# Routing tokens to experts on the chip: two experts for every token, the others in tiles of rows sorted by expert through DRAM

## The chip, the cores and the metric

One core of a Trainium2 chip runs the whole computation as one program with hand-written queues: each engine (TensorE or PE, VectorE or DVE, ScalarE or ACT, GpSimd or POOL, SyncE or SP) has its own instruction list, and semaphores join them. The metric is the device time of one execution in microseconds (us).

## The reference, cut to what matters

A (4, 128, 16, 16) input passes a convolutional linear attention, a token attention, and a mixture of experts: 1024 tokens of 128 channels, 8 experts, hidden width 384, the two best experts for each token.

```python
gate_logits = xf @ gate_w.T
weights, indices = jax.lax.top_k(gate_logits, TOP_K)
weights = jax.nn.softmax(weights, axis=-1)
combine = zeros((N, E)).at[arange(N)[:, None], indices].add(weights)
out = zeros_like(xf)
for e in range(E):
    h = silu(xf @ w1[e].T) * (xf @ w3[e].T)
    y = h @ w2[e].T
    out = out + combine[:, e:e + 1] * y
return out.reshape(B, T, D)
```

The expert layer's input is the normalized token (`_ln_t(t)`), and its result is added to `t`.

## The kernel before

Up to about 80 us the program does the convolutional part and the token attention. The depthwise taps of the queries run on DVE (L655), those of keys and values as 800 small matmuls on PE. Then two halves of 512 tokens (`hf`) pass the two attentions in turn, through short matmuls, copies on ACT and small DVE operations; `statistics`, `rsqrt` (POOL, L302) and `norm1`/`norm2` are the layer norms. POOL also computes the low parts of the first two experts' weights in this time (`low`, L296).

The expert part multiplies in fp32r with each operand split into a high part and a low rest, so that one product is three matmuls: high by high, low by high, high by low. It is channel-major: weights stand still in the array, 512 tokens stream. A step `k` of the 48 is one expert, one half and one third of the hidden width: `first(k)` issues 6 matmuls of 512 columns into two banks, ACT takes the SiLU (L484), DVE multiplies (`hidden`, L727), ACT rounds to the high part (L488), DVE subtracts for the low one (`low_hidden`, L732), and `second(k)` issues 3 matmuls of 512 columns. All 8 experts run on all tokens. On PE the order is written out: `first(k + 3)` stands ahead of `second(k)`. After each expert and half, DVE multiplies by the routing weights (`weigh`, L740) and POOL adds to the sum (`add_up`, L311). The routing weights go through DRAM once (`comb_d`) so that each can be spread over 128 partitions. The low and high parts of the weights are made two experts ahead, on POOL and ACT. The result leaves channel-major in two stores (L282, L284).

Matmuls are recorded at one helper line (L779), transposes at L790.

Of the kernel before, what the change touches and what calls it, by code (L numbers as in the profile page):

```python
# [6 lines left out]
F32R = mybir.dt.float32r  # L7
ALU = mybir.AluOpType
# [6 lines left out]
P = 128  # L15
# [30 lines left out]
STEPS = NH * HC  # L46
LAG = 3
WARM = 3
RING = 4
ALL = E * STEPS  # L50
HEAD = 2 * STEPS


C_ID, C_M8, C_M16, C_TIE = 0, C, C + VW0 // 2, C + VW0 // 2 + VW1 // 2
C_END = C_TIE + E * E

# [6 lines left out]
def build(nc, x, w_qkv, dw_kv, pw_kv, dw_q, pw_q, w_proj, a_qkv, a_out, a_b, gate_w, experts, consts, out):  # L63
    ctx = ExitStack()
    with ctx:
# [18 lines left out]
        exp_sb = sb("exp_sb", [P, E, WCOLS])  # L84
# [3 lines left out]
        tie = con[:, C_TIE:C_TIE + E * E]  # L88

# [4 lines left out]
        k0T = sb("k0T", [P, NT, C])  # L94
        v0T = sb("v0T", [P, NT, HEADS0, COL0])
        k1T = sb("k1T", [P, NT, C])
        v1T = sb("v1T", [P, NT, HEADS0, COL0])
# [24 lines left out]
        ghi = sb("ghi", [P, E], F32R)  # L122
        glo = sb("glo", [P, E], F32R)
        logitT = sb("logitT", [E, TOK])
        logit = sb("logit", [P, NT, E])
        rank = sb("rank", [P, NT, E])
        lmax = sb("lmax", [P, NT])
        lsub = sb("lsub", [P, NT, E])
        lsecond = sb("lsecond", [P, NT])
        psel = sb("psel", [P, NT, E])  # L130
        chosen = sb("chosen", [P, NT, E])
        margin = sb("margin", [P, NT, E])
        tanhs = sb("tanhs", [P, NT, E])
        comb = sb("comb", [P, E, NT])
        combT = sb("combT", [NT * E, P])
        comb_d = nc.dram_tensor("comb_d", (E, NT, P), F32, kind="Internal").ap()
        whi = sb("whi", [P, 2, WCOLS], F32R)
        wlo = sb("wlo", [P, 2, WCOLS], F32R)
        yc = sb("yc", [P, NH, BANK])
# [8 lines left out]
        acc = sb("acc", [P, NH, BANK])  # L148
        hhi, hlo = (sb(n, [P, RING, BANK], F32R) for n in ("hhi", "hlo"))
# [10 lines left out]
        t2, oT = place(dacc, 0, **tiles), place(in_q0, 1)  # L160
        sil = place(in_att0T, 0, "p (s c) -> p s c", s=2)
        hid = in_q0.rearrange("p (s c) -> p s c", s=RING)

        cb = att0
# [11 lines left out]
        def pairs(first, n=2):  # L176
# [6 lines left out]
        s_x = [sem(f"x_loaded_{hf}") for hf in range(NH)]  # L183
        s_wexp = [sem(f"experts_loaded_{u}") for u in range(2)]
# [10 lines left out]
        s_bhi, s_brow, s_ghi, s_glo = (sem(n) for n in (  # L195
            "bias_rounded", "bias_rows_step", "gate_hi_ready", "gate_lo_ready"))
# [8 lines left out]
        s_tp2, s_xhi, s_xlo, s_tpa, s_acc0 = (sem(n) for n in (  # L205
            "xf_transposed", "xhi_ready", "xlo_ready", "t2_transposed", "acc_set"))
        s_gT, s_gTc, s_gate, s_route, s_lsub, s_ldiff, s_margin, s_tanh, s_comb, s_tpc, s_combT, s_combd = (
            sem(n) for n in (
                "logits_channel_major", "logits_copied", "gate_ready", "routing_step", "logits_shifted",
                "logit_differences", "margin_ready", "tanh_ready", "comb_ready", "comb_transposed", "combT_ready",  # L210
                "comb_stored"))
        s_whi, s_wlo, s_h, s_sil, s_hid, s_hhi, s_hlo, s_y, s_yc, s_acc, s_last = (sem(n) for n in (
            "whi_ready", "wlo_ready", "h_ready", "silu_ready", "hid_ready", "hhi_ready", "hlo_ready", "y_ready",
            "y_scaled", "acc_added", "last_half_added"))
        s_cb = [sem(f"weights_spread_{u}") for u in range(2)]

        def f32(ap):
            return ap.bitcast(F32)

        def halves(t, hf):  # L220
            return t[:, hf * TH:(hf + 1) * TH, :]
# [22 lines left out]
        def work(k):  # L244

            if k < HEAD:
                return (k // HC) % 2, k // STEPS, k % HC
# [888 lines left out]
```

## Time and profile before

| | us |
|---|---|
| median of 3 runs | 192.53 (191.86 to 193.34) |
| the profiled execution | 192.28 |
| its span | 190.5 |
| PE busy | 178.7 |
| DVE busy | 149.9 |
| ACT busy | 89.7 |
| POOL busy | 62.4 |

Times in the trace count from the start of the span. A line of a timeline or of the chain begins with its start and its length in us. A group of instructions gives its count (x), busy time and mean length, and the idle time in front of it with what ended it. fp32 matmuls appear as two records each, with two weight loads (PEld).

### The profile page before, as it was taken

The numbers are of one execution on the slowest core, as the hardware profiler recorded it, in microseconds if no ns is written. First come the engines' busy times: TensorE is split into PE (matmuls) and PEld (weight loads), VectorE is DVE, ScalarE is ACT, GpSimd is POOL, SyncE is SP. The second block draws the span as 40 slices with busy tenths as digits, with TensorE's granted clock in tenths as the row PEclk, the third lists the DMA queues.
The fourth block names the chain that finished last, engine by engine and source line by source line (L and its number), as shares of the span: only waits on it lengthen the run. The fifth ranks groups of instructions, "written<-read, shape, count | busy, mean of one in ns | idle before, by whom it ended". The sixth has DMA issues, their size and how long they took to land.

```text
span 190.5 us, 3887 instructions
## 1 busy us (share of the span) xinstructions
PE 178.7 (94%) x1647; PEld 134.2 (70%) x1647; DVE 149.9 (79%) x245; ACT 89.7 (47%) x163; POOL 62.4 (33%) x48
## 2 busy tenths in 40 slices
PE   7979899996999997899999999999999999999990
PEld 4436556674889766678687888788888888888860
DVE  0799999997549677667578887967787897887984
ACT  4170090002522528347646676556755756564550
POOL 8000048004702200120021369434255543752222
PEclk9999999999999999999999999999999999999996
DMA  5999000000000000000000333300030300200202
GB/s 190 284 426 387 11 3 3 3 3 3 0 5 0 0 3 0 0 2 0 3 0 0 104 123 98 127 0 0 0 110 3 98 12 0 110 0 18 97 0 110
DMA packets 3557, 11.14 MB, mean 58 GB/s; under 512 B 914, under 2 KB 1748, under 8 KB 3284
## 3 DMA queue, kind: packets, MB, share of 16 engines
q1 hardware_dynamic: 3252, 10.44, 15.1%
q10 hardware_dynamic: 288, 0.46, 0.7%
q8 instruction: 13, 0.21, 0.5%
q14 instruction: 4, 0.03, 0.0%
HBM read 10.34 MB, written 0.56 MB: 57 GB/s over the span
## 4 chain that ended last, share of the span: by engine, by line
PE 64%; DVE 25%; POOL 3%; issue 3%; DMA 2%; ACT 1%; DVEq 0%; POOLq 0%
PE ps L779 60%; DVE dacc L655 17%; PE ps L790 3%; POOL acc L311 3%; DMA wqkv_sb<-w_qkv_d 2%; DVE yc L740 1%; DVE q L727 1%; PE ps L862 1%; DVE hlo L732 1%; DVE qpad L542 1%; ACT att0T L484 1%; DVE acc L774 1%; DVE tn L586 1%; POOL rstd L302 1%; DVE bn L567 0%
## 5 line engine op out<-in xcount | busy, mean ns | idle before, releaser
L727 DVE TENSOR_TENSOR q<-ps,att0T 128x512 f32<-128x512 f32 x48 | 33.1, 689 | 17.6 <-ACT att0T L484 17.4
L484 ACT ACTIVATE att0T<-ps 128x512 f32<-128x512 f32 x48 | 28.7, 598 | 37.4 <-PE ps L779 37.3
L732 DVE TENSOR_TENSOR hlo<-q,hhi 128x512 fp32r<-128x512 f32 x48 | 41.9, 872 | 0.1
L779 PE MATMUL ps<-xhi,whi 128*128 128x512 f32 x96 | 38.2, 398 | 0.2 <-DVE q L727 0.2
L779 PE MATMUL ps<-xhi,wlo 128*128 128x512 f32 x96 | 37.9, 395 | 0.0
L779 PE MATMUL ps<-xlo,whi 128*128 128x512 f32 x96 | 37.7, 393 | 0.0
L296 POOL TENSOR_TENSOR wlo<-exp_sb,whi 128x768 fp32r<-128x768 f32 (+1 forms) x16 | 26.6, 1670 | 25.3 <-DVE dacc L655 12.9
L655 DVE SCALAR_TENSOR_TENSOR dacc<-qpad,dwq_sb,dacc 128x1120 f32<-128x1120 f32 x24 | 34.2, 1426 | 0.8
L311 POOL TENSOR_TENSOR acc<-acc,yc 128x512 f32<-128x512 f32 x15 | 20.4, 1362 | 36.5 <-DVE yc L740 36.5
L779 PE MATMUL ps<-img,cw 32*32 32x512 f32 x800 | 28.6, 608 | 1.6 <-DVE img L647 1.0
L488 ACT CAST hhi<-q 128x512 fp32r<-128x512 f32 x48 | 29.5, 614 | 1.1 <-DVE q L727 1.0
L779 PEld LDWEIGHTS ps<-img,cw 32*32 32x32 f32 x800 | 16.6, 103 | 11.9 <-issue 6.8
L779 PEld LDWEIGHTS ps<-xhi,whi 128*128 128x128 f32 x96 | 18.0, 188 | 4.8 <-POOL wlo L296 0.6
L779 PEld LDWEIGHTS ps<-xhi,wlo 128*128 128x128 f32 x96 | 18.0, 188 | 4.2
L779 PEld LDWEIGHTS ps<-xlo,whi 128*128 128x128 f32 x96 | 18.0, 188 | 4.1
L779 PE MATMUL ps<-hlo,whi 128*128 128x512 f32 x48 | 19.1, 399 | 0.1
L779 PE MATMUL ps<-hhi,whi 128*128 128x512 f32 x48 | 19.1, 398 | 0.0
L779 PE MATMUL ps<-hhi,wlo 128*128 128x512 f32 x48 | 18.9, 393 | 0.0
L302 POOL TENSOR_TENSOR rstd<-vare,mhalf 128x4 f32<-128x4 f32 x4 | 4.4, 1106 | 30.3 <-DVE vare L574 30.3
L740 DVE TENSOR_TENSOR yc<-ps,att 128x512 f32<-128x512 f32 x16 | 10.9, 684 | 1.3 <-POOL acc L311 1.3
L779 PEld LDWEIGHTS ps<-hlo,whi 128*128 128x128 f32 x48 | 9.0, 188 | 2.6 <-DVE hlo L732 0.8
L779 PEld LDWEIGHTS ps<-hhi,whi 128*128 128x128 f32 x48 | 9.0, 188 | 2.4 <-ACT hhi L488 0.2
(133 smaller groups left out, 190.7 us busy)
## 6 DMA issues: line engine op xcount, KB each, us to landing
exp_sb<-experts_d SPq DMA_DIRECT2D x2, 2304.0 KB, 11.8
att<-comb_d SPq DMA_DIRECT2D x8, 512.0 KB, 3.6
out_d<-acc SPq DMA_DIRECT2D x2, 256.0 KB, 2.1
x_sb<-x_d SPq DMA_DIRECT2D x1, 256.0 KB, 3.3
x_sb<-x_d ACTq DMA_DIRECT2D x1, 256.0 KB, 3.8
wqkv_sb<-w_qkv_d ACTq DMA_DIRECT2D x1, 192.0 KB, 3.5
aqkv_sb<-a_qkv_d SPq DMA_DIRECT2D x1, 192.0 KB
con<-consts_d SPq DMA_DIRECT2D x1, 166.0 KB, 3.0
```

The lines of the kernel that those rows point to most:

```text
L296: nc.gpsimd.tensor_tensor(wlo[:, e % 2, at], exp_sb[:, e, at], f32(whi[:, e % 2, at]), ALU.subtract).then_inc(s_wlo, 1)
L302: nc.gpsimd.tensor_tensor(rstd[:, at], vare[:, at], mhalf[:, at], ALU.pow).then_inc(s_rstd, 1)
L311: nc.gpsimd.tensor_tensor(acc[:, hf, :], acc[:, hf, :], yc[:, hf, :], ALU.add).then_inc(s_acc, 1)
L484: nc.scalar.activation(sil[:, k % 2, :], ps[:, FIRST[0] + k % 2, :], ACT.Silu).then_inc(s_sil, 1)
L488: nc.scalar.copy(hhi[:, k % RING, :], hid[:, k % RING, :]).then_inc(s_hhi, 1)
L542: nc.vector.tensor_copy(grid[:, :, 0:H, PAD:PAD + W], banks(0).rearrange("p (b h w) -> p b h w", b=B, h=H))\
L655: nc.vector.scalar_tensor_tensor(sums, window, tap, sums, ALU.mult, ALU.add).then_inc(s_dwt, 1)
L727: nc.vector.tensor_tensor(hid[:, k % RING, :], ps[:, FIRST[1] + k % 2, :], sil[:, k % 2, :], ALU.mult)\
L732: nc.vector.tensor_tensor(hlo[:, k % RING, :], hid[:, k % RING, :], f32(hhi[:, k % RING, :]), ALU.subtract).then_inc(s_hlo, 1)
L740: nc.vector.tensor_tensor(yc[:, hf, :], ps[:, Y[e % 2][hf], :], cb[:, e % 2, cols(hf)], ALU.mult)\
L779: return nc.tensor.matmul(dst, lhsT, rhs, start=start, stop=stop, skip_group_check=onto_sum)
L790: last = nc.tensor.transpose(ps[:, bank, (t % TH) * P:(t % TH + 1) * P], src[:, t, :], ident)
```

## The change

The first two experts still run on all tokens, now in tiles of 128 tokens: 2 experts by 8 tiles, 16 fixed tiles. The other six run only on the tokens that chose them. DVE ranks the logits half by half (`ranks`, `choices`); PE counts, by matmuls with a triangular matrix and with ones, how many tokens ahead chose the same expert (`places` on PE), and DVE turns this into a row number in a DRAM table `slots_d` (`places` on DVE). POOL scatters each token's normalized row twice by indirect DMA, 16 transfers of 128 rows, each row with its token number and weight beside it. From the counts DVE makes a list of 21 tiles (`tile_list`): for each the offset of its expert's weights (`woff`) and its first row (`xrow`). SP reads `xrow` into a register for each listed tile and loads it; PE reads `woff` into a register and takes the weights at that offset. Each listed tile's result is scattered to its tokens' rows in a second table `y_d` by POOL; at the end both choices of all tokens are loaded, added together and to the residual with the fixed experts' part.

Three more things change with it. Tokens stand still in the array and weights stream: the first layer of a tile is 6 fp32r matmuls of 384 columns, its hidden product is turned by 3 transposes, and the second layer is 3 fp32 matmuls of 128 columns, without a split. All weight parts are prepared before the expert part: 8 high copies of 768 columns on ACT during the convolution, 8 low ones on POOL, four after the last tap and four between the first and the second pair of `rsqrt`. Both DRAM tables are first filled from a blank row by two DMAs on SP, and the output is token-major.

The core of the diff, PE:

```diff
-            def first(k):
-                e, hf, hc = work(k)
...
-                for which in range(2):
-                    at = slice(which * HID + hc * P, which * HID + (hc + 1) * P)
-                    last = split_mm(ps[:, FIRST[which] + k % 2, :], whi[:, e % 2, at], wlo[:, e % 2, at],
-                                    xhi[:, cols(hf)], xlo[:, cols(hf)], True, True)
-                last.then_inc(s_h, 1)
+            def first(n):
+                if n >= 2:
+                    pe.wait_ge(s_hid, n - 1)
+                if n < STATIC:
...
+                else:
+                    i = n - STATIC
+                    pe.wait_ge(s_glo, i // PAIR + 1)
+                    at = pe.value_load(woff[0:1, i:i + 1], min_val=0, max_val=(LISTED - 1) * WCOLS)
+                    g, r = (i // PAIR) % XRING, i % PAIR
+                    hi, lo = xg_hi[:, g, r * P:(r + 1) * P], xg_lo[:, g, r * P:(r + 1) * P]
+                    w_hi, w_lo = (w[:, FIXED * WCOLS:][:, bass.ds(at, WCOLS)] for w in (whi, wlo))
+                    listed[n] = w2[:, FIXED * WCOLS:][:, bass.ds(at, WCOLS)]
+                for bank, at, done in ((H1[n % 2], 0, s_h1), (H3[n % 2], HID, s_h3)):
+                    dst, cols_w = ps[:, bank, 0:HID], slice(at, at + HID)
+                    mm(dst, hi, w_hi[:, cols_w], True, False)
+                    mm(dst, hi, w_lo[:, cols_w], False, False)
+                    mm(dst, lo, w_hi[:, cols_w], False, True).then_inc(done, 1)
+            def turn(n):
+                pe.wait_ge(s_hid, n + 1)
+                if n:
+                    pe.wait_ge(s_hidT, n)
+                for c in range(HC):
+                    last = nc.tensor.transpose(ps[:, T_BANK, c * P:(c + 1) * P], hid[:, n % 2, c * P:(c + 1) * P], ident)
+                last.then_inc(s_turn, 1)
...
+            for i in range(DYN):
+                if i + 2 < DYN:
+                    first(STATIC + i + 2)
+                    if i % PAIR == 0 and i // PAIR + 2 < PAIRS:
+                        pair_turn(i // PAIR + 2)
+                if i + 1 < DYN:
+                    turn(STATIC + i + 1)
+                second(STATIC + i)
```

POOL, SP and the end on DVE:

```diff
+            for e in range(E // 2):
+                low(e)
             pool.wait_ge(s_mh, 1)
             for hf in range(NH):
                 rsqrt(hf, 0)
+            for e in range(E // 2, E):
+                low(e)
             for hf in range(NH):
                 rsqrt(hf, 1)
...
+            for t in range(NT):
+                if t % TH == 0:
+                    pool.wait_ge(s_pos, t // TH + 1)
+                    pool.wait_ge(s_wrow, CHOICES * (t // TH + 1))
+                for c in range(CHOICES):
+                    nc.gpsimd.indirect_dma_start(
+                        slots_d, bass.IndirectOffsetOnAxis(pos[:, c, t:t + 1], 0), xr[:, t, 2 * c:2 * c + C + 2], None,
+                        element_offset=2 * c, bounds_check=SROWS - 1, oob_is_err=False).then_inc(s_scat, 16)
+            for i in range(DYN):
+                pool.wait_ge(s_wts, 2 * (i // PAIR + 1))
+                pool.wait_ge(s_yout, STATIC + i + 1)
+                nc.gpsimd.indirect_dma_start(
+                    y_d, bass.IndirectOffsetOnAxis(dest[:, i:i + 1], 0), ysb(i), None,
+                    bounds_check=YROWS - 1, oob_is_err=False).then_inc(s_ysc, 16)
...
+            sp.wait_ge(s_list, 2)
+            sp.wait_ge(s_scat, 16 * CHOICES * NT)
+            for i in range(DYN):
+                at = sp.value_load(xrow[0:1, i:i + 1], min_val=0, max_val=DUMP)
+                sp.dma_start(xd[:, i, :], slots_d[bass.ds(at, P), :]).then_inc(s_xd[i // PAIR], 16)
+            sp.wait_ge(s_ysc, 16 * DYN)
+            for hf in range(NH):
+                sp.dma_start(yin[:, 0, hf * TH:(hf + 1) * TH, :],
+                             y_d[hf * BANK:(hf + 1) * BANK].rearrange("(t p) c -> p t c", p=P)).then_inc(s_yin[hf], 16)
...
+            for hf in range(NH):
+                at = tiles_of(hf)
+                dve.wait_ge(s_yin[hf], 32)
+                nc.vector.tensor_tensor(yin[:, 0, at, :], yin[:, 0, at, :], yin[:, 1, at, :], ALU.add).then_inc(s_sum, 1)
+                dve.wait_ge(s_sum, hf + 1)
+                nc.vector.tensor_tensor(yin[:, 0, at, :], yin[:, 0, at, :], t2[:, at, :], ALU.add).then_inc(s_done, 1)
```

How the instructions stand on PE in the middle of the expert part before: one step, with `first` of a later step ahead of `second` (weights `whi`, `wlo` stand, tokens `xhi`, `xlo` and hidden values `hhi`, `hlo` stream).

```order
L779 MATMUL ps<-xhi,whi 128x512
L779 MATMUL ps<-xlo,whi 128x512
L779 MATMUL ps<-xhi,wlo 128x512
L779 MATMUL ps<-xhi,whi 128x512
L779 MATMUL ps<-xlo,whi 128x512
L779 MATMUL ps<-xhi,wlo 128x512
L779 MATMUL ps<-hhi,whi 128x512
L779 MATMUL ps<-hlo,whi 128x512
L779 MATMUL ps<-hhi,wlo 128x512
```

And after, the first layer, the turn and the start of the second layer of a listed tile (`woff` is the list of offsets, `xg_hi` and `xg_lo` the gathered rows, `att0T` holds the hidden product, `exp_sb` the second-layer weights, `q` the turned hidden product).

```order
L1198 TENSOR_LOAD woff
L1198 ISA x2
L929 ISA
L929 MATMUL ps<-whi,xg_hi 128x384
L929 REGISTER_ALU
L929 MATMUL ps<-wlo,xg_hi 128x384
L929 MATMUL ps<-whi,xg_lo 128x384
L929 ISA
L929 MATMUL ps<-whi,xg_hi 128x384
L929 REGISTER_ALU
L929 MATMUL ps<-wlo,xg_hi 128x384
L929 MATMUL ps<-whi,xg_lo 128x384
```

Nine matmuls of 512 columns become six of 384 here, and each listed tile has a read into a register and register instructions between its matmuls; its second layer is three pairs of an `ISA` row and a matmul `ps<-exp_sb,q 128x128`.

POOL's queue from the weights' low parts to its end, after (before, 15 additions into `acc` and 12 further low parts followed the `rstd` rows):

```order
L362 TENSOR_TENSOR wlo<-exp_sb,whi 128x768 x4
L367 TENSOR_TENSOR rstd<-vare,mhalf 128x4 x2
L362 TENSOR_TENSOR wlo<-exp_sb,whi 128x768 x4
L367 TENSOR_TENSOR rstd<-vare,mhalf 128x4 x2
L400 DMA slots_d<-xr,pos 6272x132 x16
L407 DMA y_d<-ysb_at,dest 2048x128 x21
```

The second four low parts now stand between the two pairs of `rstd`, and the queue ends in 37 indirect transfers.

DVE in the second half's routing, after (before, the routing of both halves together stood between hidden products in three pieces, and each `low_hidden` beside them):

```order
L844 TENSOR_TENSOR att0T<-ps,att0T 128x384
L812 TENSOR_SCALAR xr<-tanhs 128x4
L813 TENSOR_SCALAR xr<-tanhs 128x4
L819 TENSOR_TENSOR over<-ps,rcon 1x48
L821 TENSOR_REDUCE ntile<-over 1x6
L822 TENSOR_TENSOR cums<-ntile,rcon 1x36
L824 TENSOR_REDUCE cum<-cums 1x6
L825 TENSOR_SCALAR skip<-ntile 1x6
L826 TENSOR_TENSOR fin<-cum,rcon 1x126
L828 TENSOR_REDUCE finished<-fin 1x21
L829 TENSOR_SCALAR woff<-finished 1x21
```

The hidden product of tile 6 follows only after this list and four more rows of it.

## Rows read from the trace of the kernel before

**Rows 1.** The page: busy time of each engine, and PE's clock in 40 slices.
```profile
PE 178.7 (94%) x1647; PEld 134.2 (70%) x1647; DVE 149.9 (79%) x245; ACT 89.7 (47%) x163; POOL 62.4 (33%) x48
PEclk9999999999999999999999999999999999999996
```

**Rows 2.** The chain that ended last (start, length, what), parts of it.
```profile
80.01 5.90 PE ps L779 x27
85.91 0.44 PE ps L790 x4
...
111.81 0.07 issue
...
120.53 62.15 PE ps L779 x267
...
184.68 1.30 PE ps L779 x4
```

**Rows 3.** Windows: the expert part, and the last 7.5 us; busy time by engine, clock.
```profile
80.00:186.00 106.00, 105.73 (x465) 83.40 (x464) 85.27 (x135) 63.71 (x116) 42.13 (x28) 1.00 0.12 41
183.00:190.50 7.50, 2.88 (x11) 1.52 (x9) 4.39 (x6) 1.43 (x3) 1.27 (x1) 0.81 0.18 70
```

**Rows 4.** Timeline of PE's weight loads: small fp32 matmuls, and a load for fp32r.
```profile
63.29 0.97 PEld L779 LDWEIGHTS ps<-aqkv_sb,tnT 128*128 128x128 f32 x8
64.18 0.30 PEld L779 LDWEIGHTS ps<-tnT,aqkv_sb 128*128 128x128 f32 x2
...
68.92 0.97 PEld L779 LDWEIGHTS ps<-kv_m,att0T 64*128 64x128 f32 x16
...
80.29 0.19 PEld L779 LDWEIGHTS ps<-xhi,wlo 128*128 128x128 f32 x1
```

**Rows 5.** Groups of instructions by line and shape, ACT and DVE.
```profile
L369 ACT CAST whi<-exp_sb 128x768 fp32r<-128x768 f32 x8 | 6.7, 833 | 0.0
L409 ACT COPY v1T<-ps 128x256 f32<-128x256 f32 x2 | 0.6, 380 | 0.0
L403 ACT COPY stage<-ps 128x512 f32<-128x512 f32 x2 | 1.1, 589 | 15.4 <-PE ps L779 15.4
L727 DVE TENSOR_TENSOR q<-ps,att0T 128x512 f32<-128x512 f32 x48 | 33.1, 689 | 17.6 <-ACT att0T L484 17.4
L563 DVE TENSOR_TENSOR att0T<-ps,rec 128x256 f32<-128x256 f32 x8 | 3.0, 419 | 0.1
L699 DVE COPY logit<-ps 128x64 f32<-128x64 f32 x1 | 0.2, 218 | 0.0
```

**Rows 6.** Timeline of POOL: low parts of weights, and the rsqrt operations.
```profile
45.58 5.52 POOL L296 TENSOR_TENSOR wlo<-exp_sb,whi 128x768 fp32r<-128x768 f32 x4 [12.87 <-DVE dacc L655]
59.80 1.02 POOL L302 TENSOR_TENSOR rstd<-vare,mhalf 128x4 f32<-128x4 f32 x1 [8.54 <-DVE vare L574]
65.05 1.01 POOL L302 TENSOR_TENSOR rstd<-vare,mhalf 128x4 f32<-128x4 f32 x1 [4.23 <-DVE vare L574]
75.79 1.01 POOL L302 TENSOR_TENSOR rstd<-vare,mhalf 128x4 f32<-128x4 f32 x1 [9.73 <-DVE vare L574]
103.96 1.85 POOL L296 TENSOR_TENSOR wlo<-exp_sb,whi 128x768 fp32r<-128x768 f32 x1 [6.51 <-ACT whi L369]
113.14 2.33 POOL L296 TENSOR_TENSOR wlo<-exp_sb,whi 128x768 fp32r<-128x768 f32 x1
```

**Rows 7.** Timeline: a weight load of PE that waited for issue.
```profile
81.54 0.18 PEld L779 LDWEIGHTS ps<-bias_r,ones_r 2*128 2x128 f32 x1 [0.37 <-issue]
```

**Rows 8.** DMA issues: tile, queue, count, KB, median us from issue to landing.
```profile
exp_sb<-experts_d SPq DMA_DIRECT2D x2, 2304.0 KB, 11.8
x_sb<-x_d SPq DMA_DIRECT2D x1, 256.0 KB, 3.3
comb_d<-combT SPq DMA_DIRECT2D x1, 32.0 KB, 1.8
```

**Rows 9.** Timeline of the end: DVE's last addition.
```profile
186.78 1.12 DVE L774 TENSOR_TENSOR acc<-acc,yc 128x512 f32<-128x512 f32 x1
```

More of the change, by code:

```diff
@@ L771, in _ @@
-            weigh(E - 1, 1)
-            dve.wait_ge(s_yc, E * NH)
-            dve.wait_ge(s_acc, place_in_order(E - 2, 1) + 1)
-            nc.vector.tensor_tensor(acc[:, 1, :], acc[:, 1, :], yc[:, 1, :], ALU.add).then_inc(s_last, 1)
+            hidden(3)
+            ranks(1)
+            hidden(4)
+            choices(1)
+            places(1)
+            hidden(5)
+            row_weights(1)
+            tile_list()
+            for n in range(6, STATIC):
+                hidden(n)
+            pair_weights(0)
@@ L961, in normed2 @@
             def normed2(hf):
[L962 to L966 removed]
+                transposes(A[hf], xr[:, :, 2:2 + C], hf, s_tp2, s_tn, NT)
             pe.wait_ge(s_l0w, 32)
@@ L1008, in _ @@
             key_values(1)
-            residual(0)
             attend(1)
@@ new lines, in pair_turn @@
+            def pair_turn(g):
+                tiles = pair_of(g)
+                pe.wait_ge(s_xd[g], 16 * (tiles.stop - tiles.start))
+                if g >= 2:
+                    pe.wait_ge(s_glo, g - 1)
+                for i in range(tiles.start, tiles.stop):
+                    last = nc.tensor.transpose(ps[:, X_BANK[g % 2], i % PAIR * P:(i % PAIR + 1) * P],
+                                               xd[:, i, 2:2 + C], ident)
+                last.then_inc(s_xt, 1)
+            pe.wait_ge(s_rcon, 16)
@@ L1050, in _ @@
+            pe.wait_ge(s_onesm, 1)
+            logits(0)
             first(0)
@@ new lines, in _ @@
+            first(3)
+            pe.wait_ge(s_t2, 2)
+            logits(1)
+            turn(2)
+            second(1)
+            first(4)
+            places(1)
+            counts()
+            turn(3)
+            second(2)
+            for n in range(3, STATIC - 2):
+                first(n + 2)
+                turn(n + 1)
+                second(n)
+            second(STATIC - 2)
+            turn(STATIC - 1)
+            second(STATIC - 1)
+            pe.wait_ge(s_list, 2)
+            pair_turn(0)
@@ L1083 @@
+            pair_turn(1)
+            first(STATIC)
+            first(STATIC + 1)
+            turn(STATIC)
+            for i in range(DYN):
+                if i + 2 < DYN:
+                    first(STATIC + i + 2)
+                    if i % PAIR == 0 and i // PAIR + 2 < PAIRS:
+                        pair_turn(i // PAIR + 2)
+                if i + 1 < DYN:
+                    turn(STATIC + i + 1)
+                second(STATIC + i)
 def kernel(x, L0_conv_w_qkv, L0_conv_w_dw, L0_conv_w_pw, L0_conv_w_proj, L1_attn_W_qkv, L1_attn_W_out,
```

641 lines of the change are left out of this document (368 added, 273 removed).

## The prediction

> **What bounds the kernel now.** I read the page first. TensorE (PE) is busy 94% of the span, DVE 79%, POOL 33% [rows 1]; its slices show PE at the full 2.4 GHz clock up to the last one. The chain that ended last says where PE is the limit [rows 2]: it begins with DVE's depthwise taps and a mixed attention stretch, and from 80.01 PE matmuls almost alone; its one piece of 62.15 us for 267 matmuls is the key row. That is 0.233 us for a 512-column fp32r matmul. The windows confirm it: from 80 to 186 us PE is busy 105.73 of 106.00 [rows 3]. So the expert part (79.95 to 185.98, 106.0 us, 432 matmuls of 0.233 = 100.6 plus small work) is paid by the column, and only work taken from PE, or idle time put into it, moves the end. After PE ends there are 4.5 us: a scaling, DVE's last addition to 187.9, and the store [rows 9]. Everything ahead of 79.95 is outside the change, except where POOL and ACT now prepare weights.
>
> **PE's work, after.** A tile is 128 tokens. Its first layer is 6 fp32r matmuls of 384 columns: 6 x 0.233 x 384/512 = 1.05 us. Its turn is 3 transposes: four take 0.44 in [rows 2], so 0.11 each, 0.33. Its second layer is 3 full fp32 matmuls of 128 columns: in [rows 4] two successive groups of four (8 records each, two passes) start 0.89 apart, so 0.22 each, 0.67. Together 2.05 us; a listed tile also turns its gathered rows, 0.11, so 2.16. Upper bound: if a weight load of 0.19 [rows 4] could not hide under a 384-column matmul of 0.175, 6 x 0.015 = 0.09 a tile, 3.3 us in all; the same row has loads of that length starting 0.12 apart, so I take none.
> - 16 fixed tiles x 2.05 = 32.8; 21 listed x 2.16 = 45.4.
> - Routing on PE: 16 logit, 12 place and 8 count matmuls, short and fp32. The nearest row is kv_m: 16 loads, two passes of 8 matmuls, 0.97 us [rows 4], so 0.12 each, 36 x 0.12 = 4.3.
> - Bias start and project1 of half 1 as before: 1.3; normed2 of half 1: 0.44.
> Sum 84.2 us instead of 106.0: PE would be done at 79.95 + 84.2 = 164.2 if it never waited.
>
> **What the edits off PE cost.** The ACT copies of weights (8 of 768 columns at 0.83 instead of 8 + 8) lie before the convolution ends, where ACT idles 15.4 us [rows 5]: nothing. POOL's low halves: two experts took 5.52 us, 1.85 for 768 columns [rows 6]. Four now follow the last tap, 45.6 + 7.4 = 53.0, before the first rsqrt's input at 59.80; the other four run from 66.1 to 73.5 and the third rsqrt's input is due at 75.79. Nothing, with 2.3 us to spare; at the 2.33 us that one took beside DVE it is still 75.4. If that cover went, each 1.85 would stand directly on the attention chain. The blanking of both tables in DRAM (4.3 MB in rows of about 0.5 KB) queues on SP behind the weights and has some 65 us; 2304 KB took 11.8 [rows 8]. Nothing. The removed residual transposes and sums were not on the chain.
>
> **Waits that the routing adds before tile 16.** DVE's small operations take 0.22 for 64 columns, 0.42 for 256 [rows 5]. Ranks of a half (5 linked) 1.75; choices 1.0; places 0.85; row weights 0.3; tile list 12 x 0.23 = 2.8; a hidden product of 384 columns 0.56. Walking the order by hand from 79.95: PE waits 1.2 for norm2 of half 1, 0.3 for places, and 1.3 at turn(6), because hidden(6) stands behind the tile list on DVE. 2.8 us in all. The fixed stage ends at 79.95 + 32.8 + 4.3 + 1.7 + 2.8 = 121.6. The first scatters can be issued at 89.2. Scatter price G: the trace has no indirect transfer. Below, POOL's floor is 1.01 us for a 4-column operation; above, its longest ordinary operation, 2.33 [rows 6]. I take 1.3, nearer the floor, as only 128 indices are worked on. 16 x 1.3 from 89.2 is 110.0, landed 1.8 later (the small store to DRAM [rows 8]); SP then reads four row numbers and loads four tiles, 5.4 us: ready at 117.2, before 121.6. So the scatters are hidden, up to G = (121.6 - 96.4)/16 = 1.57.
>
> **The switch to listed tiles** empties PE: pair_turn, then ACT's copy (0.38), DVE's subtraction (0.42) and the handshakes: 1.4 us, and 0.3 at the last tile for the single result bank.
>
> **The register read.** PE reads an expert offset from SBUF into a register for each listed tile, and 9 register instructions stand among its 12 matmuls. The trace has neither. L, the read: below 0, above 1.8, the shortest round trip through memory in [rows 8]; I take the middle, 0.9. Nine register instructions at 0.05 (an issue piece of the chain is 0.07 in [rows 2], and most are shorter) are 0.45. Ahead of the read stand the previous tile's second-layer matmuls, 0.67, which PE can still be working off. 0.9 + 0.45 - 0.67 = 0.68, less a little as some of the nine stand among queued matmuls: E = 0.6 us a tile, 21 x 0.6 = 12.6. Bounds of E: 0, and 1.8. The Trainium skill (DMA: Bandwidth & Descriptors, Latency and other measured facts) gives a tensor load a floor of about 600 ns; by it E would be 0.38 and the total, an estimate, 190.8. No row here shows one.
>
> A listed tile then lasts 2.76 on PE. ACT needs about 1.4 in it (0.48 + 0.48 + 0.28 + half of 0.38, from [rows 5] by columns), DVE 1.1, POOL's result scatter 1.3, SP's read and load 1.0. None is the bound.
>
> **The tail.** Result copy 0.3, last scatter 1.3, landing 1.8, loading the results 3.3 (256 KB [rows 8]), four 512-column additions of 0.69 (as L727 in [rows 5]; the one of [rows 9] took 1.12 beside POOL's) for the two halves 2.7, store and end 2.6 (187.9 to 190.5 [rows 9]), handshakes 0.3: 12.3 us where 4.5 stood.
>
> **Sum.** 164.2 + 2.8 + 1.4 + 0.3 + 12.6 + 12.3 = 193.6 span; the profiled execution took 192.28 at a span of 190.5, so 1.8 more: **195.4 us**. That run is 0.13% below the median of 192.53. PE gives back 21.8 us; 17.1 of it goes to waits and 7.8 to the tail. Within 1% of before is 190.6 to 194.5, about what can be told from no change here.
>
> **Rivals.**
> - *Register reads hidden.* If PE's sequencer runs far enough ahead, E is 0 to 0.2: 182.8 to 187.0 us, faster by 3 to 5%. For it: 32 loads and matmuls were issued in 0.97 us [rows 4], 0.03 each, while a listed tile has 2.16 us of array work for some 30 such. Against it: the offset is needed by the very next matmul and nothing prefetches it. It decides for faster as long as E stays under 0.37. Chance 0.30.
> - *Scatters late.* At G = 2.0 the first pairs are ready at 96.4 + 32 = 128.4, a stall of 6.8 us before tile 16, with 0.7 more at the last scatter. PE would be idle long enough that its clock may fall, as it does in the last window of the trace, where PE stands idle (0.81 granted [rows 3]); 1 us for that. 203.9 us. It decides from G = 1.57. For it: the same 768-column operation of POOL took 1.85 in one place and 2.33 in another, beside DVE [rows 6]. Chance 0.18.
> - *The sequencer is the bound.* The read is not hidden at all and each register-addressed matmul waits for its address: E = 0.9 + 0.45 = 1.35 or, at the upper bound, 1.8: 211 to 221 us. For it: a weight load of PE waits 0.37 us for "issue" at a change of work, with no register in play [rows 7]. Against it: 0.67 us of matmuls are queued ahead. Chance 0.15. The Trainium skill (TensorE: Matmul & The Clock Gate, Step-by-step: what each phase is for) puts a matmul handled by the sequencer's own code at about 62 ns against the decoder's. The 0.03 a piece in [rows 4] shows that this does not hold for fixed addresses here; no row says it of register ones, and by it the 12 passes with such addresses and their 12 loads would come to an estimated 1.5 us a tile, which with the read is this rival.
> - Forecast as summed (E 0.4 to 0.9, G under 1.57): 190 to 201 us, chance 0.37.
>
> **Numbers.** Faster: the first rival's 0.30 and 0.04 of the forecast's low edge, 0.34. Same: 0.12 of the forecast. Slower: 0.21 of it and both others, 0.54. Range: the forecast's own is 190 to 201; down to 184.5 it takes in most of the first rival (0.23 of 0.30), up to 211 the second and the edge of the third. About 0.2 stays outside.
>
> **What would show it.** A listed tile every 2.76 us on PE, with idle time after each second layer put down to issue; 2.16 means the first rival, 3.5 the third. Fixed tiles 2.05 apart, with one gap at the seventh. The last row scatter on POOL before 115; if PE waits for a pair's load between fixed and listed tiles, the second rival. PE's last matmul near 181 and 12.3 us behind it. DVE and ACT under 60% in the listed stage. It would be wrong altogether if 384-column matmuls or the small fp32 ones do not scale by columns, or if the POOL work ahead of 75.79 runs late.

## The result: 6.7% slower, and the profile after

The changed kernel took 207.38 us (median of 4 runs, 204.91 to 209.68) against 192.94 for the kernel before on the same chip: 1.067 times as long, with an interval of 1.056 to 1.077. The forecast was 195.4 us, with a range of 184.5 to 211. Two of the four runs, the profiled one (209.68 us, mean clock 0.894) and one of 208.43, were disturbed and do not enter the ratio, so the spans below are some 2% longer than in the undisturbed runs of 204.91 and 206.34, whose clock, 0.917, is still below the 0.992 of the kernel before.

The page of the changed kernel: busy time of each engine, and PE's clock in 40 slices. They answer to [rows 1].
```profile
PE 180.0 (87%) x1840; PEld 150.4 (72%) x1840; DVE 111.0 (53%) x259; ACT 80.1 (39%) x177; POOL 65.6 (32%) x63
PEclk9999789999999976955589699999699999999955
```
PE was to lose 21.8 us of work and is busy longer than before. The second line gives most of the reason: a matmul at half clock takes, and counts as busy time, up to twice as long. The 7 in the fifth slice (21 to 26 us) and the digits 5 to 7 in the middle are new; in [rows 1] there is none of them.

The chain of waits of the changed kernel (start, length, what): the listed tiles, and the end. They answer to [rows 2, 9].
```profile
152.15 0.33 PE ps L1214 x3
152.48 1.75 PE ps L929 x12
154.23 0.33 PE ps L1214 x3
154.55 1.73 PE ps L929 x12
156.28 0.22 PE ps L1237 x2
156.50 0.33 PE ps L1214 x3
...
196.04 2.11 DMA y_d<-ysb_at,dest
...
198.17 3.91 DMA att<-y_d
```
The turns (L1214) stand 2.27 and 2.08 us apart in alternation: a tile with its pair's turn of gathered rows (L1237) and one without. That is 2.17 us on average, and no piece between them is called "issue". In these tiles the register read costs the array nothing. This is the first rival's sign, in a kernel that became slower.

Windows of the changed kernel (stretch, length; then PE, PEld, DVE, ACT and POOL busy; granted clock, DMA share, GB/s). They answer to [rows 3], where one row of 106 us has the clock at 1.00.
```profile
76.00:82.00 6.00, 6.00 (x31) 4.51 (x31) 2.35 (x7) 1.21 (x3) 2.99 (x2) 0.52 0.01 3
82.00:88.00 6.00, 4.73 (x55) 3.98 (x53) 3.87 (x18) 3.59 (x6) 1.01 (x1) 1.00 0.00 0
89.00:105.00 16.00, 15.70 (x61) 14.64 (x62) 7.85 (x34) 3.12 (x7) 1.35 (x2) 0.50 0.00 1
105.00:115.50 10.50, 10.50 (x87) 10.42 (x86) 5.35 (x18) 3.03 (x8) 7.66 (x8) 0.97 0.13 39
115.50:119.00 3.50, 3.50 (x18) 3.40 (x17) 0.56 (x1) 1.48 (x4) 0.00 (x0) 0.56 0.01 2
...
147.00:150.00 3.00, 3.00 (x10) 3.00 (x10) 0.92 (x4) 0.55 (x2) 0.00 (x0) 0.50 0.28 67
150.00:194.00 44.00, 43.41 (x318) 42.17 (x317) 20.67 (x64) 28.01 (x70) 18.37 (x19) 1.00 0.11 30
```
In the rows from 76, 89, 115.5 and 147 PE runs at the 1.2 GHz level for all or nearly all of the time, and it is all but fully busy, so the lower clock is paid in full: 0.48 x 6 = 2.9 us in the first. In the expert part it is 7.7 us (from its start at 90.21 to 105.6, where the full clock is back), 1.7 (115.5 to 119.6) and 1.7 (146.66 to 150.2). Each stretch is preceded by a stretch in which PE idled or worked on small matmuls only.

POOL's timeline of the changed kernel, to be read beside [rows 6]: rsqrts and low parts; and DVE's of the same time.
```profile
65.48 1.04 POOL L367 TENSOR_TENSOR rstd<-vare,mhalf 128x4 f32<-128x4 f32 x1 [10.02 <-DVE vare L644]
70.73 1.01 POOL L367 TENSOR_TENSOR rstd<-vare,mhalf 128x4 f32<-128x4 f32 x1 [4.21 <-DVE vare L644]
71.71 7.29 POOL L362 TENSOR_TENSOR wlo<-exp_sb,whi 128x768 fp32r<-128x768 f32 x4
85.74 1.01 POOL L367 TENSOR_TENSOR rstd<-vare,mhalf 128x4 f32<-128x4 f32 x1 [6.75 <-DVE vare L644]
```
```profile
71.88 1.92 DVE L676 TENSOR_SCALAR eq<-eq 128x512 f32<-128x512 f32 x1
73.83 0.69 DVE L678 SCALAR_TENSOR_TENSOR att0T<-ps,eq 128x512 f32<-128x512 f32 x1
74.44 1.36 DVE L649 TENSOR_SCALAR tn<-ps,mv,rstd 128x128 f32<-128x128 f32 x4
```
The first three rsqrts were at 59.80, 65.05 and 75.79 before [rows 6]. The first is now 5.7 late, so something ahead of it costs 5.7 us in this execution; from the second to the third there are 15.0 us instead of 10.7, so something between them costs 4.3. Together these are nearly the whole delay of the expert part, which starts at 90.21 instead of 79.95. Both causes lie in edits that the prediction put at nothing, and the DVE row is the trigger of the second: one minimum over 512 columns took 1.92 us beside POOL's low parts (0.42 before). PE's timeline shows who waited for it:
```profile
74.90 1.43 PE L940 MATMUL ps<-con,tn 128*128 128x128 f32 x4 [1.55 <-DVE tn L649]
76.26 1.98 PE L929 MATMUL ps<-kv_m,att0T 64*128 64x68 f32 x16
```
The second row is the one that took 1.11 in the kernel before: it is at half clock.

### The profile page after: what moved, and what is told of

The parts are those of the page before. It is cut to its first block and busy times, and to the rows that moved or that the text cites. A ratio compares the mean times of both kernels' runs of the same rounds, so it can differ in the third digit from the quotient of the medians.

```text
span 207.7 us, 4901 instructions
## 1 busy us (share of the span) xinstructions
PE 180.0 (87%) x1840; PEld 150.4 (72%) x1840; DVE 111.0 (53%) x259; ACT 80.1 (39%) x177; POOL 65.6 (32%) x63
## 2 busy tenths in 40 slices
DMA packets 17913, 15.48 MB, mean 75 GB/s; under 512 B 1942, under 2 KB 16932, under 8 KB 17636
## 5 line engine op out<-in xcount | busy, mean ns | idle before, releaser
L407 POOL DMA_INDIRECT y_d<-ysb_at,dest x21 | 20.4, 970 | 45.5 <-ACT ysb_at L547 44.5
L929 PE MATMUL ps<-exp_sb,q 128*128 (+1 forms) x222 | 31.7, 280 | 1.6 <-ACT q L542 0.6
L929 PEld LDWEIGHTS ps<-exp_sb,q 128*128 128x128 f32 x222 | 28.2, 195 | 2.4 <-ACT q L542 1.4
L929 PEld LDWEIGHTS ps<-img,cw 32*32 32x32 f32 x800 | 16.2, 104 | 15.6 <-issue 10.6
L536 ACT ACTIVATE att0T<-ps 128x384 f32<-128x384 f32 x37 | 18.2, 491 | 22.8 <-PE ps L929 22.8
L542 ACT COPY q<-ps 128x384 f32<-128x384 f32 x37 | 17.7, 479 | 16.9 <-PE ps L1214 16.8
L400 POOL DMA_INDIRECT slots_d<-xr,pos x16 | 15.8, 985 | 14.4 <-issue 8.0
L1214 PE MATMUL ps<-con,att0T 128*128 128x128 f32 x111 | 19.2, 284 | 0.8 <-DVE att0T L844 0.8
L929 PE MATMUL ps<-whi,xg_hi 128*128 x42 | 16.7, 398 | 1.8 <-DVE xg_lo L854 1.8
L1214 PEld LDWEIGHTS ps<-con,att0T 128*128 128x128 f32 x111 | 14.8, 149 | 2.1 <-DVE att0T L844 1.1
L929 PE MATMUL ps<-wlo,xg_hi 128*128 x42 | 14.7, 351 | 0.0
L929 PE MATMUL ps<-whi,xlo 128*128 128x384 f32 x32 | 12.3, 385 | 0.0
L929 PE MATMUL ps<-wlo,xhi 128*128 128x384 f32 x32 | 12.3, 383 | 0.0
## 6 DMA issues: line engine op xcount, KB each, us to landing
exp_sb<-experts_d SPq DMA_DIRECT2D x2, 2304.0 KB, 12.7
```

The source lines that it names most:

```text
L400: nc.gpsimd.indirect_dma_start(slots_d, bass.IndirectOffsetOnAxis(pos[:, c, t:t + 1], 0), xr[:, t, 2 * c:2 * c + C + 2], None, element_off ...
L407: nc.gpsimd.indirect_dma_start(y_d, bass.IndirectOffsetOnAxis(dest[:, i:i + 1], 0), ysb(i), None, bounds_check=YROWS - 1, oob_is_err=False ...
L536: nc.scalar.activation(sil[:, n % 2, :], ps[:, H1[n % 2], 0:HID], ACT.Silu).then_inc(s_sil, 1)
L542: nc.scalar.copy(hidT[:, n % 2, :], ps[:, T_BANK, 0:HID]).then_inc(s_hidT, 1)
L929: return nc.tensor.matmul(dst, lhsT, rhs, start=start, stop=stop, skip_group_check=onto_sum)
L1214: last = nc.tensor.transpose(ps[:, T_BANK, c * P:(c + 1) * P], hid[:, n % 2, c * P:(c + 1) * P], ident)
```

## The experiments

The theory after the result: the read is hidden by the array's work; the loss is made (a) by the blanking of the tables during the convolution, (b) by the low parts of POOL beside DVE and the clock that falls behind the idle time, (c) by the clock falling again in the expert part, and (d) by an emptier switch to the listed tiles than was priced. The rival: the loss is spread over the added routing work itself, and none of (a) to (d) can be had back. All ratios below are to the kernel before, on the same chip.

**All low parts early.** The second four are made straight after the first, ahead of the first rsqrt.
```diff
-            for e in range(E // 2):
+            for e in range(E):
                 low(e)
             pool.wait_ge(s_mh, 1)
             for hf in range(NH):
                 rsqrt(hf, 0)
-            for e in range(E // 2, E):
-                low(e)
```


> All eight low parts of the weights stand ahead of the first pair of rsqrt on POOL (14.4 us from 48.3, so to 62.7, while rsqrt's input is due at 65.2). Theory A (POOL's low parts between the two pairs block a DVE operation on SBUF, 1.92 us instead of 0.42, PE then idles and its clock falls for the rest of the attention): L676 is back at 0.42, the granted clock stays 1.0 from 72 to 88, PE's expert part starts at about 85.5 instead of 90.2, and the kernel takes 3 to 9 us less than the changed one (about 197 to 203 us; the upper end if the clock also holds at the start of the expert part). Rival B (the clock falls because the expert part's start has too little work on PE, whatever came before): the attention gets 1.5 us shorter, the clock still falls when the expert part starts, 203 to 205 us.

Measured: 198.72 us (5 runs), ratio 1.035 (1.032 to 1.039), where the change has 1.067. The windows of its trace, and the group of DVE's minimum (count, busy, mean ns, idle before):
```profile
74.00:84.00 10.00, 8.69 (x85) 6.85 (x84) 6.89 (x26) 4.80 (x8) 1.01 (x1) 1.00 0.01 2
85.00:97.00 12.00, 11.27 (x43) 10.30 (x44) 5.42 (x22) 2.59 (x5) 0.61 (x1) 0.50 0.00 0
```
```profile
L674 DVE TENSOR_SCALAR eq<-eq 128x512 f32<-128x512 f32 x2 | 0.8, 417 | 0.0
```
The minimum is back at 0.42, the clock holds through the attention stretch, and from the second to the third rsqrt there are 10.75 us again (71.41 to 82.16); the four executions that keep the low parts there have 15.0 to 15.4. So (b) is shown, with its size: four POOL operations cost 4.3 us by way of one DVE operation of 1.5 us too many and the clock that fell behind it. The expert part starts at 86.64, where 85.5 was expected, since the first rsqrt came 0.7 later here (66.16). And the clock falls at the start of the expert part all the same: that much of Rival B is true, though the time is under its 203 to 205.

**Blanking after the convolution.** One wait ahead of SP's two large stores.
```diff
             sp.wait_ge(s_zrow, 2)
+            sp.wait_ge(s_conv, 1)
```


> SP issues the two DMAs that blank the DRAM tables only when the convolution is done; nothing else is moved. Theory A (some 8300 small descriptors in the DMA rings hold up the fetching of PE's instructions during the convolution): PE's waits for issue under the convolution's matmuls (10.6 us of weight load gaps, 6.8 before) are back at about 7, the granted clock stays 1.0 from 22 to 28, DVE's taps are done no later than before, 2 to 3 us less in all. Rival B (the front is late because of what ACT and POOL prepare in it): the gaps go, but the last tap stays at 48.2 and the total within 0.5 us of the changed kernel's. Either way the fall of the clock after 75 us stays. The scatters must not start later than now, at 104.7.

Measured: 203.89 us (4 runs), ratio 1.059 (1.054 to 1.065); the interval overlaps that of the change, so as a time the gain isn't settled. By the two ratios it is 1.4 us, where 2 to 3 were expected. The place is clear in POOL's timeline:
```profile
59.64 1.04 POOL L368 TENSOR_TENSOR rstd<-vare,mhalf 128x4 f32<-128x4 f32 x1 [7.10 <-DVE vare L645]
...
80.03 1.01 POOL L368 TENSOR_TENSOR rstd<-vare,mhalf 128x4 f32<-128x4 f32 x1 [6.88 <-DVE vare L645]
```
The first rsqrt is where it was before (59.80), and the third is 20.4 behind it, as in the change (20.3), where the kernel before has 16.0: (b) is still there. Groups of PE's weight loads in the convolution (busy, mean ns, idle before, its cause), of the changed kernel and of this one (the kernel before has 11.9 of idle time, 6.8 of it for issue):
```profile
L929 PEld LDWEIGHTS ps<-img,cw 32*32 32x32 f32 x800 | 16.2, 104 | 15.6 <-issue 10.6
```
```profile
L930 PEld LDWEIGHTS ps<-img,cw 32*32 32x32 f32 x800 | 16.4, 103 | 12.8 <-issue 7.4
```
With the stores beside it the convolution has 3 us more in which the loads wait for "issue", that is for nothing that the profile names. The changed kernel moves 17,913 packets where the one before moved 3,557, more than half of the difference by these stores (6,272 + 2,048 rows), and the page also lists queues of kind "instruction" (0.25 MB); so a possible reading is that the fetch of PE's instructions waits behind the stores. No run shows that.

How much the stores cost differs between executions. The kernels with four and with six register reads, further down, have them at the same place, and there the first rsqrt is only 2.4 and 2.6 us late:
```profile
62.22 1.04 POOL L367 TENSOR_TENSOR rstd<-vare,mhalf 128x4 f32<-128x4 f32 x1 [9.86 <-DVE vare L644]
```
```profile
62.40 1.04 POOL L367 TENSOR_TENSOR rstd<-vare,mhalf 128x4 f32<-128x4 f32 x1 [10.05 <-DVE vare L644]
```
Their weight loads waited 12.3 and 12.7 us for "issue", no less than the 10.6 of the change. In the change (5.7) and with the low parts early (6.4) two things are added: the convolution's matmuls start some 2 us later (13.65 and 13.27 instead of 11.48 and 11.42), and the granted clock is 0.83 for 10 us during it. Neither stands in the five executions without the stores at this time, nor in the other two with them. So it is shown that moving the stores gives the front back, that they cost some 2.5 us each time and up to 6.4; the path, and what adds the rest, are open.

**Both edits.**

> Both moves together. If the two are independent, the gains of the two runs before add up: 5 to 12 us less than the changed kernel, 194 to 201 us. If the clock's falls are one chain that either idle stretch starts, the sum is less than the parts.

Measured: 199.67 us (4 runs, 195.57 to 201.05, too far apart for an interval). The median lies within the 194 to 201 us expected; the shortest is 1.018 times the kernel before. The expert part starts at 81.74. Of the 1.8 us left over to the 79.95, 1.7 lie between the second and third rsqrt (64.87 and 77.27, 12.4 instead of 10.7), where the clock is 0.76 from 70 to 76 with no POOL work beside DVE; the switch kernel below, the same up to this point, starts at 79.73. So in the start the two edits do give all back. In the time it can't be seen, since the clock took part of it again: it is 0.62 from 76 to 92.

**More register reads.** Four and then six reads of the same cell where one stands, to weigh a read that can't hide.
```diff
+                    for _ in range(3):
+                        pe.value_load(woff[0:1, i:i + 1], ...)
                     at = pe.value_load(woff[0:1, i:i + 1], ...)
```


> The changed kernel with four register reads of the same offset for each listed tile on PE instead of one. Theory A (PE's sequencer runs so far ahead that the one read is fully hidden under queued matmuls; the listed tile took 2.16 us with it): with three more reads a tile lasts longer only when four reads and the issue of its instructions exceed 2.16 us; with a read of 0.6 to 0.9 us that is 3 to 4.5 us a tile, 20 to 45 us more in all. Rival B (a read costs the sequencer next to nothing, 0.1 us or less): the tile stays at 2.16 and the time unchanged.

> The changed kernel with six reads of the offset for each listed tile instead of one; with four, a listed tile took 3.92 us on PE instead of 2.16, so PE's sequencer was the bound there. Two more reads give the price of one: half of what the tile grows by. If one read costs 0.6 us the tile takes 5.1 us and the sequencer needed 2.1 us with one read, just hidden; if it costs 0.9 us, 5.7 us and 1.2 us, hidden with room to spare.

Measured: 239.06 and 268.97 us, one run each. PE's timeline with four reads, and with six, the first matmul of a listed tile and of the sixteenth after it:
```profile
156.00 0.43 PE L929 MATMUL ps<-whi,xg_hi 128*128 x1 [1.65 <-issue]
...
219.17 0.44 PE L929 MATMUL ps<-whi,xg_hi 128*128 x1 [1.57 <-issue]
```
```profile
158.93 0.44 PE L929 MATMUL ps<-whi,xg_hi 128*128 x1 [0.59 <-issue]
...
242.50 0.43 PE L929 MATMUL ps<-whi,xg_hi 128*128 x1 [1.34 <-issue]
```
A tile lasts (219.17 - 156.00)/16 = 3.95 us with four reads and (242.50 - 158.93)/16 = 5.22 with six: 0.64 us for each read. The Trainium skill (DMA: Bandwidth & Descriptors, Latency and other measured facts) has a floor of about 600 ns for it; the trace agrees. Now the sequencer is the bound, so one tile of everything else that it issues is 3.95 - 4 x 0.64 = 1.39 us, and with one read 2.03: 0.14 us less than the 2.17 of the array. The single read is hidden, by a small margin, and a second one would not be.

At the first listed tile, where nothing is queued, a read is paid. These are its rows with four and with six reads; with one, the gap is 1.76 (146.66, shown at the switch below):
```profile
141.58 0.68 PE L929 MATMUL ps<-whi,xg_hi 128*128 x1 [3.79 <-issue]
```
```profile
144.64 0.68 PE L929 MATMUL ps<-whi,xg_hi 128*128 x1 [5.07 <-issue]
```
Each read more makes the gap longer by (3.79 - 1.76)/3 = 0.68 and (5.07 - 3.79)/2 = 0.64, so some 0.65 of the 1.76 is the one read, although the trace puts the whole gap down to DVE.

**A switch that keeps PE fed.** On top of both edits, the first pair's turn stands ahead of the last fixed tile's turn, and the last two fixed second layers stand one ahead of and one behind the first listed first layer; ACT and DVE are reordered to match.
```diff
-            second(STATIC - 2)
-            turn(STATIC - 1)
-            second(STATIC - 1)
             pe.wait_ge(s_list, 2)
             pair_turn(0)
+            turn(STATIC - 1)
+            second(STATIC - 2)
+            first(STATIC)
             pair_turn(1)
-            first(STATIC)
+            second(STATIC - 1)
             first(STATIC + 1)
             turn(STATIC)
```


> Both moves of the run before (low parts early, blanking late) and a pipelined passage from fixed to listed tiles: the first gathered pair is turned before the last fixed tile's second layer, and the first listed tile's first layer stands between the second layers of the last two fixed tiles; ACT and DVE in the same order. In the changed kernel PE took 6.6 us from the last fixed first layer to the first listed one for 3.1 us of work, and its clock then fell for about 3 us. Theory A (that gap is only the dependences of the drain): 3 to 5 us less than with both moves alone, 192 to 197 us. Rival B (the gap is the arrival of the gathered rows after the scatters): PE waits at the first pair's turn instead, nothing gained.

Measured: 192.86 us (10 runs), ratio 1.005 (1.002 to 1.008): with this all but half a per cent of the loss is gone. Against the four runs of both edits that is 1.3% less than the shortest and 3.4% less than their median; those four lie too far apart for a size. PE's timeline at the switch, of the changed kernel and then of this one:
```profile
143.53 0.94 PE L929 MATMUL ps<-exp_sb,q 128*128 128x128 f32 x6 [0.57 <-ACT q L542]
144.30 0.60 PE L1237 MATMUL ps<-con,kv_all 128*128 128x128 f32 x4
146.66 0.68 PE L929 MATMUL ps<-whi,xg_hi 128*128 x1 [1.76 <-DVE xg_lo L854]
```
```profile
129.03 0.43 PE L928 MATMUL ps<-whi,xg_hi 128*128 x1 [0.84 <-issue]
```
The idle 1.76 becomes 0.84, most of which can be the read, and the smaller waits of 0.45 and 0.57 around it go: 1.9 us. The clock stays at 1.00 here, where the change has 0.50 from 147 to 150. That isn't shown to be the switch's doing: with the old switch the half clock also stands in the kernels "blanking late" and "both", but not in "low parts early" or with the fillers below, whose gap is the same. At the start of the expert part the clock falls as before (0.50 from 80 to 90).

**Filler matmuls.** On top of both edits (not of the switch), ten matmuls of 512 columns, whose results nobody reads, stand in the attention stretch ahead of the expert part, where PE idles.
```diff
+            pe.wait_ge(s_wlo, 1)
+            fill(4)
             attend(1)
             normed2(0)
+            fill(4)
             attend_turn(1)
+            fill(2)
```


> Both moves, and ten 512-column matmuls of no use (4 before attend(1), 4 before attend_turn(1), 2 behind it) in places where PE waits before the expert part; their results are overwritten. They are 2.3 us of work into 3 to 4 us of waits. Theory A (the clock falls at the start of the expert part because PE idles and then gets only short matmuls): the granted clock holds 1.0 from 76 to 92 us, where it was 0.50 for 12 us; 4 to 6 us less than without them, 192 to 195 us. Rival B (the clock falls for what comes after, the 8-column logit matmuls): it still falls at about 84, and the time is the same or up to 1 us more.

Measured: 193.38 us (10 runs), ratio 1.002 (0.998 to 1.007). Windows of its trace:
```profile
76.00:92.00 16.00, 15.61 (x110) 13.11 (x108) 10.89 (x44) 5.64 (x13) 3.15 (x3) 1.00 0.01 2
98.00:102.00 4.00, 4.00 (x23) 4.00 (x23) 0.42 (x1) 0.74 (x2) 2.38 (x3) 0.59 0.12 37
```
The start of the expert part, which ran at 0.50 in the change, now holds 1.00 with the same routing work in it, which shows (c) for this stretch: its slowness was the clock, not the routing work. The clock falls later, at the end of a run of thirty short matmuls that count tokens, during which PE was never idle. The same stands in the changed kernel at 115.5, behind its `chosen,ones_m` matmuls.

**All of it**, with the counting matmuls in three places between the layers.
```diff
             places(1)
-            counts()
             turn(3)
             second(2)
-            for n in range(3, STATIC - 2):
+            counts(range(0, 3))
+            first(5)
+            turn(4)
+            counts(range(3, 6))
+            second(3)
+            counts(range(6, NT))
+            for n in range(4, STATIC - 2):
```


> Both moves, the pipelined passage, the ten filling matmuls, and the eight count matmuls spread over three places instead of standing together behind places(1), where PE had 3.4 us of matmuls of 8 to 32 columns and its clock fell after them. If the falls of the clock are what the routing costs, the mean granted clock is above 0.98 and the kernel takes 183 to 188 us, faster than both kernels. If they come from somewhere else, 190 to 196 us.

Measured: 188.24 us (4 runs, 187.87 to 189.2), ratio 0.981 (0.977 to 0.986): faster than both kernels, and just above the 183 to 188 expected. Windows of its trace:
```profile
76.00:83.00 7.00, 6.76 (x52) 5.49 (x50) 3.82 (x12) 1.51 (x3) 0.64 (x1) 1.00 0.00 0
83.00:87.00 4.00, 4.00 (x16) 3.69 (x16) 2.58 (x15) 0.61 (x3) 0.00 (x0) 0.57 0.02 4
76.00:170.00 94.00, 92.47 (x670) 88.86 (x669) 45.89 (x156) 49.84 (x123) 33.94 (x36) 0.98 0.12 33
```
The mean over the expert part is 0.98, the clock holds where the counts stood together, and it fell once, at 83, although the order up to there is that of the filler kernel, whose clock held: what decides that fall is open. The fillers still have a case: all seven executions without them run at half clock for some 10 us or more at the start of the expert part; this one does for 4, the filler kernel not at all.

That spreading the counts is what keeps the clock up is not shown. The thirty stand together in eight executions. Behind them the clock falls in five (the change, blanking late, both, six reads, fillers) and holds in three (low parts early, four reads, the switch), as in this row of the switch kernel, whose thirty end at 102:
```profile
102.00:105.50 3.50, 3.50 (x29) 3.46 (x29) 0.56 (x1) 1.93 (x6) 1.44 (x2) 1.00 0.09 28
```
What this kernel gains over the fillers alone, 2.1% by the ratios, is the switch and the counts together.

When the expert part starts in each profiled execution (us), how long it is from there to the end of the span, and the time of each kernel as a ratio to the kernel before on the same chip:

| kernel | start | from there | span | ratio |
|---|---|---|---|---|
| before | 79.95 | 110.6 | 190.5 | 1 |
| the change | 90.21 | 117.5 | 207.7 | 1.067 |
| low parts early | 86.64 | 113.3 | 199.9 | 1.035 |
| blanking late | 84.50 | 117.5 | 202.0 | 1.059 |
| both | 81.74 | 117.4 | 199.1 | 1.018 to 1.047 (single runs) |
| both and the switch | 79.73 | 109.6 | 189.3 | 1.005 |
| both and the fillers | 80.58 | 110.0 | 190.6 | 1.002 |
| all | 80.15 | 106.4 | 186.5 | 0.981 |

Starts and spans are those of one execution each, and the four-read and six-read kernels, with the change's front, start at 87.13 and 87.31. The start is settled by the first two edits and by the clock ahead of it, the rest by the clock and the switch. The prediction's sum from the start to the end of the span, with the read taken out, was 193.6 - 79.95 - 12.6 = 101.1. The best kernel's 106.4 is 5.3 above that: 3.6 of routing matmuls (below), 1.7 of clock in 83 to 87 and 0.4 of tail make 5.7, so the waits that the sum held were a little too many.

## Why the prediction held in its total and not in its steps

The time lies 6.1% above the 195.4, inside the range and on the side given the larger chance. But it is above the 190 to 201 of the forecast's own mechanism: the part of the range in which it lies was there for late scatters and for a sequencer that is the bound, and neither happened. The way there was another, and that the number fell inside is luck. The terms, in the profiled execution:

- **The start of the expert part, "everything ahead of 79.95 is outside the change": wrong, +10.3.** "The blanking ... Nothing": 5.7 us here, some 2.5 of them each time. The prediction asked only whether the stores finish in time. They did; what they slow while they run was not asked. "POOL's low halves ... Nothing, with 2.3 us to spare": 4.3 us. POOL's own time was right (7.29 against 7.4), and the third rsqrt never waited for POOL. The step asked whether POOL is late and not what its work does to an engine beside it, although [rows 6] has the sign of it, the 2.33 beside 1.85. The Trainium skill (SBUF — State Buffer, Who interferes with whom) makes the port pair of DVE and GpSimd an exclusive lock held for a whole instruction; the trace agrees: 1.92 us for the minimum beside POOL, 0.42 without.
- **The read, E = 0.6, +12.6: wrong.** It is 0, but for some 0.65 us once, at the first listed tile. The price of a read was not far off (0.64 where 0.9 was taken), what hides it was mis-sized. The prediction let 0.67 us of queued matmuls cover it, the previous second layer. But when the sequencer comes to the read, the work queued is as much as the sequencer is ahead, and it gains 0.14 us on the array each tile (2.03 against 2.17). The right question was whether the sequencer's sum per tile is under the array's. The first rival asked just that, and its mechanism is the one that holds.
- **Routing matmuls, 4.3: too small by 3.6.** In the trace such a matmul takes 0.22 at full clock, with its 8 columns no less than a second-layer matmul with 128:
```profile
107.91 0.37 PE L929 MATMUL ps<-gate_sb,xhi 128*128 128x8 f32 x2
108.14 0.37 PE L929 MATMUL ps<-gate_sb,xlo 128*128 128x8 f32 x2
```
  They start 0.22 to 0.23 apart, so 36 of them are 7.9 us. The row taken was of 64-row weights (0.12); [rows 4] had the 128-row one beside it, two groups of eight loads in 0.89, and with that the term would have been right. With so few columns the weight loads fill the time: in the run of thirty they are busy 3.43 of 3.50 us. Why a pass with 64-row weights took half as long is not shown.
- **The clock: not in the sum, +11.1** (7.7, 1.7 and 1.7, as read at the windows). The prediction had it only in the second rival, at 1 us, and only where PE waits for a transfer. It looked for idle time that is long; in the change the clock fell behind idle pieces of 0.9 to 1.8 us each and behind small matmuls with no idle time at all.
- **The switch, 1.4: 3.5, with the one unhidden read in it.** The last fixed first layer ends at 140.12, the first listed one starts at 146.66, with 3.1 us of work between. The step took ACT's copy and DVE's subtraction once; PE also waited 0.45 and 0.57 for ACT's copies of the last fixed tiles, with nothing else to do.
- **Waits before tile 16, 2.8: 0.8.** The gap at the seventh tile is there, 0.78 instead of 1.3, for the reason given. The 1.2 for norm2 and 0.3 for places are not; that isn't the half clock's doing, since the filler kernel, at full clock there, has only 0.16 ahead of one second layer.
```profile
123.61 0.55 PE L1214 MATMUL ps<-con,att0T 128*128 128x128 f32 x3 [0.78 <-DVE att0T L844]
```
- **The tail, 12.3: 12.8** (PE ends at 194.9, the span at 207.7). Two steps of it moved: the loading of the results took 3.91 instead of 3.3, and the last scatters queue on POOL 1.48 apart.
- **Right:** a fixed tile takes 2.06 by the turns of PE's timeline (2.05 in the sum), a listed one 2.17 without the read (2.16); and the price of a scatter, by POOL's:
```profile
127.78 0.49 PE L1214 MATMUL ps<-con,att0T 128*128 128x128 f32 x3
129.84 0.49 PE L1214 MATMUL ps<-con,att0T 128*128 128x128 f32 x3
```
```profile
121.24 0.97 POOL L400 DMA_INDIRECT slots_d<-xr,pos  x1 [6.45 <-DVE xr L813]
...
130.17 0.97 POOL L400 DMA_INDIRECT slots_d<-xr,pos  x1 [0.30 <-issue]
```
  It is (130.17 - 121.24)/7 = 1.28 us in the second half (the eighth of these starts at 130.17, the first at 121.24) where 1.3 was taken. The last one was to start before 115: 10.3 us of the delay are the late start of the expert part, and the second half's also waited 6.45 for DVE's rows. They are hidden all the same, so the second rival is out: PE reaches the listed tiles at 144.3, and what it waits for there is DVE's low part, not the pair's load. From 150 to 194 us DVE is busy 47% and ACT 64% (28.01 of 44), above the 60% said, as its 1.4 us a tile were right and the tile is shorter; neither bounds anything.

PE's end moved from the forecast 181.3 to 194.9, by 13.6. The terms give 10.3 - 12.6 + 3.6 + 11.1 + 2.1 - 2.0 = 12.5, with 1.1 left over. The total came near because a cost that isn't there stood for costs that were not looked for; that is no support for the method. Had the read been priced right, the forecast would have been 182.8, and wrong by 25 us.

The rival among the causes, that nothing can be had back, is out: by the ratios the best kernel is 8% shorter than the change. Beside the fall at 83 and the fall behind the counts, two things stay open. Where the runs of the change that took 204.91 and 206.34 save 3 to 5 us against the profiled one isn't seen; the 3 us by which the front is shorter in the four-read and six-read kernels would nearly do. And the blanking alone is shown by its place and not by a time that stands clear of its interval.

## What to carry to other kernels

Before an edit is put at nothing because its engine has time to spare, ask what else uses what it uses: here POOL's work beside DVE cost 4.3 us and stores beside the convolution 2.4 to 6.4, and moving the same work to another moment gave it back. A read into a register is free as long as the sequencer's own sum for one turn of the loop stays under the array's, so add up both; where the queue has run empty it is paid. And when work is taken from PE, price the clock: idle pieces and runs of tiny matmuls can be paid a second time by the full-size matmuls behind them, though not in every execution. Interleaving at the change of stages took most of the gap away; whether spreading tiny matmuls out helps is still to be shown.

## What the hardware showed that was not expected

- The granted clock fell to 0.50 while PE was busy without a gap, behind thirty short matmuls in a row (3.50 us at 111.52). It did so in five of the eight executions that have them in a row, and stayed at 1.00 in the other three.
- Useless work can pay: with ten filler matmuls of 512 columns, some 2.3 us of PE, the clock was 1.00 from 76 to 92, where it had been 0.62; in the last kernel, with the same fillers, it fell for 4 us.
- A register read of PE from SBUF costs 0.64 us of its sequencer, and matmuls whose address is in a register cost the array nothing measurable: 0.175 us for 384 columns, as with fixed addresses.
- One DVE minimum, SBUF to SBUF, beside POOL's subtraction took 1.92 us instead of 0.42, while DVE operations that read PSUM beside it kept their 0.69.
- An indirect scatter of 128 rows by POOL: 0.97 us and 0.30 between, landed 2.1 to 2.3 us after its start.
